# A grouped expert product in front of an adapter layer: folds through the staging tiles, and activation loads moved from SyncE to GpSimd

**Profile.** One profiled execution on the slowest core, in us unless ns is written; L12 is line 12 of the kernel. 1 busy time (PEld: TensorE's weight loads), 2 busy tenths in 40 slices (PEclk: granted clock), 3 DMA queues, 4 the chain that ended last, 5 costly groups with the idle time before them and its releaser, 6 DMA issues.

```text
span 1620.3 us, 28129 instructions
## 1 busy us (share of the span) xinstructions
PE 1514.8 (93%) x6356; PEld 1206.6 (74%) x6357; DVE 778.5 (48%) x1202; ACT 383.8 (24%) x492; POOL 314.9 (19%) x367
## 2 busy tenths in 40 slices
PE   5849999999988899999896999999999999999998
PEld 2638888788776688888674788888888888888886
DVE  5555467655666645755656443333333333333331
ACT  3332334333333323433334210110101101101010
POOL 1221221112211122211112122122121221221211
PEclk9969999999999999999998999999999999999999
DMA  8967767787677777768776655555555555555553
GB/s 158 266 170 160 187 163 168 167 194 165 159 163 166 164 191 166 165 165 181 171 160 171 202 155 145 141 141 142 138 142 144 134 142 142 142 143 131 144 139 78
DMA packets 195558, 257.75 MB, mean 159 GB/s; under 512 B 30928, under 2 KB 155856, under 8 KB 195536
## 3 DMA queue, kind: packets, MB, share of 16 engines
q1 hardware_dynamic: 125984, 157.86, 40.9%
q10 hardware_dynamic: 59184, 76.57, 19.8%
q0 software_dynamic: 10368, 23.09, 5.3%
HBM read 181.93 MB, written 79.69 MB: 161 GB/s over the span
## 4 chain that ended last, share of the span: by engine, by line
PE 45%; SPq 20%; DMA 16%; issue 8%; DVE 7%; ACT 2%; ACTq 1%; DVEq 0%
PE ps L630 15%; PE ps L631 15%; PE ps L632 15%; DMA w_raw<-in_L_cond_weight_dram 14%; SPq L170 9%; SPq L161 5%; SPq L183 5%; DVE w_turn L438 3%; DVE w_lo L508 3%; DVE x_turn L528 1%; ACT w_hi L328 1%; DMA w_raw<-weff 1%; ACTq L318 1%; DMA weff<-lora_sb 1%; ACT lora_sb L369 0%
## 5 line engine op out<-in xcount | busy, mean ns | idle before, releaser
L630 PE MATMUL ps<-w_hi,x_hi 128*128 x2096 | 838.2, 400 | 71.3 <-ACT stage L353 45.9
L631 PE MATMUL ps<-w_lo,x_hi 128*128 x2096 | 835.9, 399 | 0.0
L632 PE MATMUL ps<-w_hi,x_lo 128*128 x2096 | 835.4, 399 | 0.0
L630 PEld LDWEIGHTS ps<-w_hi,x_hi 128*128 128x128 f32 x2096 | 398.1, 190 | 174.2 <-issue 78.1
L632 PEld LDWEIGHTS ps<-w_hi,x_lo 128*128 128x128 f32 x2096 | 398.1, 190 | 96.8
L631 PEld LDWEIGHTS ps<-w_lo,x_hi 128*128 128x128 f32 x2096 | 398.4, 190 | 96.1
L336 ACT ACTIVATE x_hi<-x_turn 128x512 fp32r<-128x512 f32 x272 | 157.9, 624 | 739.6 <-DVE x_turn L528 372.7
L170 POOL DMA_DIRECT2D x_raw<-in_x_dram x288 | 155.8, 574 | 700.3 <-DVE x_turn L528 650.4
L535 DVE TENSOR_TENSOR x_lo<-x_turn,x_hi 128x512 fp32r<-128x512 f32 x272 | 176.4, 689 | 184.8 <-ACT x_hi L336 184.3
L312 POOL TENSOR_TENSOR stage<-stage,w_raw 128x1024 f32<-128x1024 f32 x64 | 154.0, 2407 | 570.5 <-DMA stage<-in_x_dram 570.5
L438 DVE STREAM_TRANSPOSE w_turn<-w_raw 128x1024 f32<-128x1024 f32 x136 | 167.2, 1240 | 197.6 <-DMA w_raw<-in_L_cond_weight_dram 179.3
(11 more groups left out here) (73 smaller groups left out, 24.7 us busy)
## 6 DMA issues: line engine op xcount, KB each, us to landing
w_raw<-in_L_cond_weight_dram SPq DMA_DIRECT2D x256, 256.0 KB, 5.4
y_scr<-stage ACTq DMA_DIRECT2D x144, 256.0 KB, 3.5
x_raw<-y_scr SPq DMA_DIRECT2D x128, 256.0 KB, 2.7
stage<-in_x_dram SPq DMA_DIRECT2D x128, 256.0 KB, 3.6
out_dram<-stage ACTq DMA_DIRECT2D x128, 256.0 KB, 2.9
x_raw<-in_x_dram SPq DMA_DIRECT2D x288, 64.0 KB, 3.1
x_raw<-in_x_dram POOLq DMA_DIRECT2D x288, 64.0 KB, 2.6
weff<-lora_sb ACTq DMA_DIRECT2D x2, 2048.0 KB, 11.5
```

The source lines that it names most:

```text
L630: mm(ps[b][:, cols], x_hi[b][:, t, :], hi, start=t == 0, stop=False)
L631: mm(ps[b][:, cols], x_hi[b][:, t, :], lo, start=False, stop=False)
L632: last = mm(ps[b][:, cols], x_lo[b][:, t, :], hi, start=False, stop=t == KT - 1)
```

**Timings so far.**

| what | value |
|---|---|
| time, median of 3 (lowest, highest) | 1625.02 us (1622.72, 1629.48) |
| profiled execution: span | 1620.3 us |
| mean granted TensorE clock | 0.975 |
| TensorE matmul busy | 1514.8 us (93%) |
| VectorE busy | 778.5 us (48%) |
| ScalarE busy | 383.8 us (24%) |
| GpSimd busy | 314.9 us (19%) |
| moved by DMA | 257.75 MB, mean 159 GB/s |

**Reference program.**

```python
# x (128, 64, 1024) f32; ids (128,) in 0..15; weight (16, 1024, 1024)
# lora_A (8, 16, 1024); lora_B (8, 1024, 16); W (1024, 1024); bias (1024,)
y    = einsum('bsi,boi->bso', x, weight[ids])           # one expert per sample
h    = einsum('bsd,nrd->nbsr', y, lora_A)
lora = einsum('nbsr,nor->bso', h, lora_B * (2 * lora_weights)[:, None, None])
out  = x + einsum('bsd,od->bso', y, W) + bias + lora
```

**Patch.** The folds no longer go through a tile of 8 x 4 KB per partition (`lora_sb`, placed over a weight buffer) and two stores of 2 MB; each goes through one of the two staging tiles and is stored by itself, 512 KB, and the third and later ones wait for the store two before. A fold now takes every eighth row of weff, so B comes in one transfer and GpSimd sorts it. The lora products are issued ahead of the routing tables' ones, and ScalarE's table load is provoked early. VectorE and ScalarE no longer wait for the stores of weff before expert 1. The accumulation of W is issued between later activation loads. SyncE issues no activation loads of the expert stage; GpSimd issues both samples of each slot. The second half of expert 0's load is issued ahead of the wait for the tables.

```diff
@@ SyncE
-            sp.wait_ge(tables, 1)
-            for n in range(2):
-                load_second_x(n, n)
             load_expert(0, w[0], range(LOADS // 2, LOADS))
-            load_second_x(2, 0)
+            sp.wait_ge(tables, 1)
             load_rank(1)
-            load_second_x(3, 1)
-            with sp.Fori(0, (SLOTS - RING) // 2) as g:
-                for b in range(2):
-                    load_second_x(2 * g + (RING + b), b)
-                    load_next_expert(2 * g + b)
-            load_next_expert(SLOTS - RING)
+            with sp.Fori(0, SLOTS - AHEAD) as slot:
+                load_next_expert(slot)
@@ GpSimd
+            pool.wait_ge(b_loaded, 16)
+            nc.gpsimd.tensor_copy(b_sb[:, :, :, :], b_raw[:, :, :, :].rearrange("p n f r -> p f n r")).then_inc(b_sorted, 1)
+            def load_x(n, b):
+                for h in range(2):
+                    sample = entry(pool, slot_sample, 2 * n + h, SAMPLES - 1)
+                    load_sample(pool, n, b, h, sample)
             pool.wait_ge(tables, 1)
             for n in range(AHEAD):
-                load_first_x(n, n % 2)
-            for p in range(2):
-                pool.wait_ge(stored[p], 16)
-            for f in range(FOLDS):
-                rows = slice(f * P, (f + 1) * P)
-                pool.dma_start(weff[rows, :], base_w[rows, :], accum_op=ALU.add,
-                               max_dma_last_dim=4 * D).then_inc(weff_ready, 16)
-            load_first_x(AHEAD, AHEAD % 2)
-            with pool.Fori(RING // 2, SLOTS // 2) as g:
+                load_x(n, n % 2)
+            for n in range(AHEAD, AHEAD + 2):
+                load_x(n, n % 2)
+                for f in range((n - AHEAD) * FOLDS // 2, (n - AHEAD + 1) * FOLDS // 2):
+                    pool.wait_ge(stored[f % 2], 16 * (f // 2 + 1))
+                    pool.dma_start(fold_rows(weff, f), fold_rows(base_w, f), accum_op=ALU.add,
+                                   max_dma_last_dim=4 * D).then_inc(weff_ready, 16)
+            load_x(AHEAD + 2, (AHEAD + 2) % 2)
+            with pool.Fori((AHEAD + 3) // 2, SLOTS // 2) as g:
                 for b in range(2):
-                    load_first_x(2 * g + b, b)
+                    load_x(2 * g + b, b)
@@ ScalarE
-            for n in range(NLORA):
-                act.dma_start(b_sb[:, :, n, :], lora_b[n].rearrange("(f p) r -> p f r", p=P)).then_inc(lora_loaded, 16)
+            act.dma_start(b_raw[:, :, :, :].rearrange("p n f r -> p n (f r)"),
+                          lora_b.rearrange("n (p f) r -> p n (f r)", f=FOLDS)).then_inc(b_loaded, 16)
...
+            act.wait_ge(routing, 1)
+            nc.scalar.activation(warm[:, :], ones[:, 0:1], COPY)
...
             def move_fold(f):
                 act.wait_ge(tile_done, f + 1)
-                nc.scalar.activation(lora_sb[:, f, :], ps[f % RING][:, :], COPY).then_inc(moved, 1)
-                if f % (FOLDS // 2) == FOLDS // 2 - 1:
-                    act.wait_ge(moved, f + 1)
-                    half = f // (FOLDS // 2)
-                    act.dma_start(weff[half * HALF:(half + 1) * HALF, :].rearrange("(f p) n -> p f n", p=P),
-                                  lora_sb[:, half * FOLDS // 2:(half + 1) * FOLDS // 2, :]).then_inc(stored[half], 16)
+                if f >= 2:
+                    act.wait_ge(stored[f % 2], 16 * (f // 2))
+                nc.scalar.activation(stage[f % 2][:, :], ps[f % RING][:, :], COPY).then_inc(moved, 1)
+                act.wait_ge(moved, f + 1)
+                act.dma_start(fold_rows(weff, f), stage[f % 2][:, :]).then_inc(stored[f % 2], 16)
+            move_fold(0)
+            for c in range(CHUNKS // 2):
                 round_w(0, 0, [c])
-                for _ in range(n):
-                    move_fold(next(folds))
+                move_fold(c + 1)
             round_x(0, 0)
             for c in range(CHUNKS // 2, CHUNKS):
                 round_w(0, 0, [c])
-                for f in folds:
-                    move_fold(f)
-                    break
+                if c + 1 < FOLDS:
+                    move_fold(c + 1)
             for n in range(1, AHEAD):
                 round_x(n, n)
-            for p in range(2):
-                act.wait_ge(stored[p], 16)
@@ VectorE
-            for p in range(2):
-                dve.wait_ge(stored[p], 16)
             prepare_w(1, 1)
```

More of the change, by code:

```diff
@@ L46, in grouped_adaln_ffn_kernel @@
     FOLDS = D // P
+    FOLD_STORES = 16 * FOLDS // 2
     assert NLORA * RANK == P and 2 * TOK == P and SLOTS % RING == 0 and TILES % RING == 0
@@ L66, in grouped_adaln_ffn_kernel @@
         w_lo = nc.alloc_sbuf_tensor_at("w_lo", [P, 2, KT, D], f32r, offset=base + 2 * EXPERT_BYTES)
-        lora_sb = nc.alloc_sbuf_tensor_at("lora_sb", [P, FOLDS, D], f32, offset=base + EXPERT_BYTES)
         spare = base + 3 * EXPERT_BYTES
         a_sb = nc.alloc_sbuf_tensor_at("a_sb", [P, D], f32, offset=spare)
-        b_sb = nc.alloc_sbuf_tensor_at("b_sb", [P, FOLDS, NLORA, RANK], f32, offset=spare + 4 * D)
-        bt_sb = nc.alloc_sbuf_tensor_at("bt_sb", [P, D], f32, offset=spare + 8 * D)
+        b_raw = nc.alloc_sbuf_tensor_at("b_raw", [P, NLORA, FOLDS, RANK], f32, offset=spare + 4 * D)
+        b_sb = nc.alloc_sbuf_tensor_at("b_sb", [P, FOLDS, NLORA, RANK], f32, offset=spare + 8 * D)
+        bt_sb = nc.alloc_sbuf_tensor_at("bt_sb", [P, D], f32, offset=spare + 12 * D)
         w_raw = [sb(f"w_raw{b}", [P, 2 * P // BLK, SEG], f32) for b in range(2)]
@@ L80, in grouped_adaln_ffn_kernel @@
         bias_sb = w_raw[0][:, 0:D // SEG, :].rearrange("p m n -> p (m n)")
-        spare_at = [spare + 12 * D]
+        spare_at = [spare + 16 * D]
         def scratch(name, shape, dt):
@@ L121, in grouped_adaln_ffn_kernel @@
         coef = sb("coef", [P, 1], f32)
+        warm = sb("warm", [P, 1], f32)
         scaled_coef = sb("scaled_coef", [P, 1], f32)
@@ L127, in grouped_adaln_ffn_kernel @@
         ids_loaded = sem("ids_loaded")
-        lora_loaded = sem("lora_loaded")
+        b_loaded = sem("b_loaded")
+        a_loaded = sem("a_loaded")
+        coef_loaded = sem("coef_loaded")
         iotas = sem("iotas")
@@ L133, in grouped_adaln_ffn_kernel @@
         tables = sem("tables")
+        b_sorted = sem("b_sorted")
         b_turned = sem("b_turned")
@@ L158, in grouped_adaln_ffn_kernel, with fold_rows @@
         block = ctx.enter_context(nc.Block())
+        def fold_rows(tensor, f):
+            return tensor.rearrange("(p f) n -> f p n", f=FOLDS)[f]
         def entry(eng, table, i, top):
@@ L187, in one @@
                 return tensor[bass.ds(i, 1)].rearrange("a s n -> (a s) n")
-            def load_second_x(n, b):
-                sample = entry(sp, slot_sample, 2 * n + 1, SAMPLES - 1)
-                load_sample(sp, n, b, 1, sample)
             def load_y(t, group, u):
@@ L200, in load_y @@
                 last = [u + EXPERTS // 2 - (p if isinstance(group, int) else 0) for p in range(2)]
-                stores = [sp.snap(group * (32 * RING // 2) + 16 + 32 * (last[p] // 2 + 1))
+                stores = [sp.snap(group * (32 * RING // 2) + FOLD_STORES + 32 * (last[p] // 2 + 1))
                           for p in range(2)]
@@ L242, in _ @@
             load_expert(0, w[0], range(0, LOADS // 2))
+            load_expert(0, w[0], range(LOADS // 2, LOADS))
             sp.wait_ge(tables, 1)
-            for n in range(2):
-                load_second_x(n, n)
-            load_expert(0, w[0], range(LOADS // 2, LOADS))
-            load_second_x(2, 0)
             load_rank(1)
-            load_second_x(3, 1)
-            with sp.Fori(0, (SLOTS - RING) // 2) as g:
-                for b in range(2):
-                    load_second_x(2 * g + (RING + b), b)
-                    load_next_expert(2 * g + b)
-            load_next_expert(SLOTS - RING)
+            with sp.Fori(0, SLOTS - AHEAD) as slot:
+                load_next_expert(slot)
             for u in range(AHEAD):
@@ L263, in _ @@
             for t in range(2):
-                sp.wait_ge(stored[t], 16 + 32 * (SLOTS // 2))
+                sp.wait_ge(stored[t], FOLD_STORES + 32 * (SLOTS // 2))
                 load_rest(t, t)
@@ L287, in _ @@
             nc.gpsimd.iota(chan_i[:, :], [[0, 1]], base=0, channel_multiplier=1).then_inc(iotas, 1)
-            def load_first_x(n, b):
-                sample = entry(pool, slot_sample, 2 * n, SAMPLES - 1)
-                load_sample(pool, n, b, 0, sample)
+            pool.wait_ge(b_loaded, 16)
[4 more added lines that the diff above has]
+                    load_sample(pool, n, b, h, sample)
             pool.wait_ge(tables, 1)
             for n in range(AHEAD):
-                load_first_x(n, n % 2)
-            for p in range(2):
-                pool.wait_ge(stored[p], 16)
-            for f in range(FOLDS):
-                rows = slice(f * P, (f + 1) * P)
-                pool.dma_start(weff[rows, :], base_w[rows, :], accum_op=ALU.add,
```

(53 more changed lines are left out.)

**Predicted.** TensorE was taken to bound most of the kernel, with a floor of about 1458 us and 162 us reachable by reordering. From 1625 us, 50 for the expert stage and 25 for the start came off: 1550 us, between 1518 and 1590.

**Outcome.** The kernel now needs 3.5% less time.

The kernel after takes 1568.11 us (median of 4, 1567.68 to 1570.0) beside 1624.33 us before: ratio 0.9652, 95% interval 0.9636 to 0.9668, so 56 us or 3.5% faster. (The kernel before ran a fourth time beside it, hence 1624.33 where the table has 1625.02.) The profiled execution spans 1566.0 us at a mean granted clock of 0.982, beside 1620.3 us and 0.975.

The account below looks back on a forecast made before the run.

Parts of the forecast that it names:

- the weights come late because they stand behind 4.8 us of issues a slot: Expert stage, SyncE's queue: four activation transfers plus table reads a slot, about 4.8 us, precede the next expert's weight load.
- The sum of 20 us of issue and 30 us of loading for an expert: Expert stage: some 20 us of issue and 30 us of loading exceed an expert of four slots, 44 us.
- The term of 50 us for the expert stage: Expert stage, 320 to 960 us: weights alone on the queue save 35 us of idle and 15 us of lowered clock.
- The term of 25 us for the start: Start of the kernel: 25 us saved, 8 earlier at the first product, the rest from the gap before expert 1.
- VectorE's wait for the weff stores: Start: this wait holds expert 1's turns until 59.50 us, and the change removes it; part of the 25 us.
- the 8 counted: Start: TensorE's first product, at 42 us before, comes 8 us earlier; part of the 25 us.
- ScalarE's wait for each fold's store may hold expert 0: Start: ScalarE waits for a 512 KB store before every fold from the third, which may hold expert 0's rounding; no size given.
- GpSimd's eight issues a slot, about 6 us, stay under the 11.1 us of a slot: Expert stage: GpSimd's eight activation transfers a slot take about 6 us, under the 11.1 us of a product.
- The other side: Fold stores queue behind weights, late accumulation delays activations, bandwidth holds the steady stage: about 1640 us; slower by over 0.5%: 0.04.

**Why the prediction was right in direction, half right about the queue, and wrong about the start.**

**The main cause.** SyncE's queue carried the weights behind the activations, and the expert stage was held by when each next expert's first load was issued. With the activation loads moved to GpSimd (and the second half of expert 0's load issued earlier), the folds left as they were, the kernel took 1583.95 us beside 1624.07; with the folds part alone, 1622.65. TensorE's idle time between 320 and 960 us fell from 50.3 to 17.3 us in the whole change.

**That the weights come late because they stand behind 4.8 us of issues a slot.** This held, and it was half of the matter. With SyncE issuing four transfers a slot again, free of waits and with a sixteenth of the bytes, the kernel took 0.9883 of the time of the kernel before, where the changed kernel takes 0.9652: 37.5 us for issuing and reading the table, and 37 with full transfers. The other half the prediction did not name: each of those issues stood behind a wait for VectorE to have turned an earlier slot. With that wait alone on SyncE and no issue, the kernel took 1623.29 us, and the whole gain was gone. The two costs do not add, as each holds the next expert's first load back by the same 25 us or so, to the time at which VectorE asks for it. So it was in part luck that the whole term came: the issues were counted, and the wait, which alone could have kept the 50 us, went with them because it belonged to the same loads.

The sum of 20 us of issue and 30 us of loading for an expert came out right with other parts. In the kernel before, an expert's weights started every 49.7 us (341.19, 390.91 and 440.62 us), but 18.2 of these lie between its first and last weight issue and 31.5 in the activation loads with their waits.

The page of the Trainium skill titled "Trainium Kernel Development and Optimization", section "Key Constraints", says that issuing DMAs from several engines only saves the sequencer's issue time. By that rule the run with issues alone agrees, at 37 us; the run with the wait alone does not, as it loses 56 us with no issue on the queue, and there the measurement decides: the move also took a wait out of the weights' way.

**The term of 50 us for the expert stage** (35 of idle time, 15 of lowered clock). Measured: 33.0 us of idle time between 320 and 960 us (50.3 to 17.3; the prediction read 48 for the 50.3). The clock's part is 14.9 us less busy time over the whole kernel for the same instructions, about 16 us of it in this stage by the rate of its matmuls, less small losses elsewhere. This term was sized well.

**The term of 25 us for the start.** This is the step that failed. The prediction said that VectorE's wait for the weff stores held expert 1's turns until 59.50 us, and that with it gone the gap before expert 1 would shrink. The turns did begin earlier, at 54.45 us, and the first product too, 36.5 us where it was 42.2: 5.7 us of the 8 counted. (Of the lora work only B's turn and scaling moved ahead of the tables' products on TensorE; the folds themselves still follow them.) Expert 1's first product came at 100.78 us where it was 105.11: about 4 us saved of 25, and TensorE's idle time before 120 us fell by 6.3. The wait for the stores was only 3.96 us of VectorE's time; its stops for expert 1's weights were 21.43 us and are 23.05. The gap was held by expert 1's last two loads of 1 MB. The very last transfer was issued 11.1 us earlier than before (65.41 us for 76.52), but took 25.3 us to land where it took 18.6, beside the eight accumulations into weff. With the accumulations moved behind the loads of slots 8 to 15 the gap of TensorE fell from 21.75 to 1.44 us and the kernel to 1548.71 us, 17 us by the ratios. So most of the missing 20 us was there to be had, but by this placement, which the change did not make. The word "later" in the change was true of the issue order only: the accumulations were issued from 60.0 us on in the kernel before and from 56.5 to 66.0 us now, so they still fell on the loads of expert 1.

**That ScalarE's wait for each fold's store may hold expert 0.** It did a little: the chain of waits passes through a store of 7.23 us before the fold at 45.30 us, and TensorE's busy time from 40 to 60 us is 15.8 of 20 us where it was 18.0.

**That GpSimd's eight issues a slot, about 6 us, stay under the 11.1 us of a slot.** From 320 to 800 us TensorE never waited for it, though VectorE's waits for activations rose from 32.6 to 113.4 us over the kernel. In the empty slots of 819 to 837 us, which take TensorE far less than 11.1 us each, the issues do not stay under: there TensorE waits 14.3 us in three pieces for activations, where it waited 7.7 us in two. The weff load that is now in time pays for it: the gap of 7.70 us before TensorE's first product after the weff load, at 867.34 us in the kernel before, is gone, and from 800 to 960 us the idle time is 17.3 us, and was 25.3.

**The other side** (1640 us, if bandwidth and not issue held the stage) did not occur: the DMA share rose from 0.75 and 0.74 (320 to 480 and 480 to 640 us) to 0.79 and 0.80 and the matmuls had no gap.

**What to carry to other kernels.**

Look at what an in-order queue must pass, issues and waits alike, between the last transfer of one block and the first of the next, and compare it with the time at which the consumer asks for the next block; here about 25 us of either for each expert put 37 us or more on the kernel. Give the transfers that need a lead a queue of their own, and move side traffic not merely behind some other issue but out of the stretch in which a load that the main engine waits for is in flight. Before a wait is credited with a gap, check what lands last when the gap ends. Here the store that the prediction named had landed by 59.5 us in the kernel before, and the folds' moves that TensorE had to wait for were done by 46.3 us in the kernel after, while the gaps ended at 105 and 101 us, behind weights that landed at 95.1 and 90.7.

**What the runs showed of the hardware that was not expected.**

SyncE's issue of a 64 KB transfer and of one of 4 KB cost the same: sixteen of them with their table reads took 19.98 us (from 355.04 us) and 19.75 us (from 356.56 us). Two kernels that keep different halves of the old order, the wait alone and the issues alone, gave back 56 and 37 us of the same 56: such costs must not be summed. Eight accumulating transfers of 512 KB had a median landing of 14.9 us when issued within 10 us beside weight loads, and 8.4 us when issued one by one between 103.9 and 175.4 us. In the stretch from 60 to 92 us the crowded ones went with a median of 16.2 us for a 256 KB weight transfer, which was 6.5 us without them.
